# A fused token-mixing and mixture-of-experts kernel: the expert tile table in units of 128 rows, with 65 tiles of 256 rows and ten of 128

## The diff under test

The table counts in units of U = 128 rows. Of each 15 tiles, numbers 7 and 14 have 128 rows, the other 13 have 256. An expert's pairs of units go to the large tiles and its odd unit, if it has one, to a small tile; pairs that are left over are split over small tiles, and odd units over large ones. All engines take the size from the tile's number: the transposed load, the up-projection's columns, GELU, product, high and low part (128 columns each), the down-projection (10 matmuls in place of 20), the weighting, and one scatter in place of two. The semaphore counts of the scatters follow. VectorE's table calculation has 35 operations in place of 19, of which 18 in place of 17 are each waited for, and six copies from PSUM in place of two.

The diff, cut:

```diff
     W, R = 15, 5
+    U = S // 2
+    HALVES = (7, 14)
+    NF, NU = NT // W * (W - len(HALVES)), NT // W * len(HALVES)
     PADROW = E * CAP
     NOWHERE = 1 << 20
+    assert NT % W == 0 and 2 * NF + NU >= 2 * N // U + E - 1 and NF >= 2 * N // S and NU >= E - 2
     assert C == P and KR == 3 and KS == 2 and NG % 2 == 0 and E == 12 and H % T_LEN == 0
 
     xg_d = x.rearrange("b t c -> (b t) c").rearrange("(g j p) c -> g p j c", j=J, p=P)
...
-        tab = sb("tab", [P, 6, E], F32)
+        tab = stat[:, :, :].rearrange("p t k -> p (t k)")[:, 0:6 * 2 * E].rearrange("p (k e) -> p k e", k=6)
...
-        txT = [a[:, n * S:(n + 1) * S].bitcast(F16).rearrange("p (l n) -> p l n", l=2)
-               for a, m in ((hidw, 8), (ctw[:, 4 * H:], W - 8)) for n in range(m)]
+        txT = [a[:, n * S:n * S + (U if c0 + n in HALVES else S)].bitcast(F16).rearrange("p (l n) -> p l n", l=2)
+               for a, c0, m in ((hidw, 0, 8), (ctw[:, 4 * H:], 8, W - 8)) for n in range(m)]
...
+                    step(nc.vector.memset(row(2), 1.0))
+                    link(nc.vector.tensor_scalar(half, own, float(NF), None, ALU.is_ge))
+                    step(nc.vector.tensor_tensor(own_half, own, half, ALU.mult))
+                    step(nc.vector.tensor_scalar(floor1, half, 2.0 * NF, None, ALU.mult))
+                    step(nc.vector.tensor_scalar(rate2, half, 0.5, 0.5, ALU.mult, ALU.add))
+                    step(nc.vector.tensor_scalar(minus, half, -1.0, None, ALU.mult))
+                    step(nc.vector.scalar_tensor_tensor(key2, half, -float(NF + NU), own_up, ALU.mult, ALU.add))
+                    link(nc.vector.scalar_tensor_tensor(key1, half, float(NF), own2, ALU.mult, ALU.add))
+                    link(nc.vector.tensor_tensor(key1, key1, own_half, ALU.subtract))
 
                     dve.wait_ge(cnt_done, 1)
                     link(nc.vector.tensor_copy(counts[:, :], p_cnt))
                     nc.vector.tensor_tensor(padat[:, :], counts[0:1, :], ebase[0:1, :], ALU.add).then_inc(tab_done, 1)
-                    link(nc.vector.tensor_scalar(tabi[:, 0, :], counts[:, :], float(S - 1), None, ALU.add))
-                    link(nc.vector.tensor_scalar(tabi[:, 1, :], tabi[:, 0, :], S.bit_length() - 1, None,
+                    link(nc.vector.tensor_scalar(tabi[:, 0, :], counts[:, :], float(U - 1), None, ALU.add))
+                    link(nc.vector.tensor_scalar(tabi[:, 1, :], tabi[:, 0, :], U.bit_length() - 1, None,
                                                  ALU.logical_shift_right))
-                    link(nc.vector.tensor_copy(row(0), tabi[:, 1, :]))
-                    link(nc.vector.memset(row(2), 1.0))
+                    step(nc.vector.tensor_scalar(tabi[:, 2, :], tabi[:, 1, :], 1, 1, ALU.logical_shift_right,
+                                                 ALU.logical_shift_left))
+                    link(nc.vector.tensor_scalar(tabi[:, 3, :], tabi[:, 1, :], 1, None, ALU.bitwise_and))
+                    link(nc.vector.tensor_copy(row(0), tabi[:, 2:4, :].rearrange("p a e -> p (a e)")))
                     link(nc.vector.tensor_tensor_scan(row(1), row(2), row(0), 0.0, ALU.mult, ALU.add))
-                    link(nc.vector.tensor_tensor(row(3), row(1), row(0), ALU.subtract))
-
-                    link(nc.vector.scalar_tensor_tensor(row(4), row(3), -float(S), ebase[:, :], ALU.mult, ALU.add))
-
-                    link(nc.vector.tensor_scalar(row(5), row(1), tileno[:, 0:1], None, ALU.is_le))
+
+                    step(nc.vector.tensor_tensor(row(3), row(1), row(0), ALU.subtract))
+                    step(nc.vector.tensor_tensor(col(2), every, pairs, ALU.subtract))
+                    link(nc.vector.scalar_tensor_tensor(col(3), rate2, pairs, key2, ALU.mult, ALU.add))
+                    step(nc.vector.scalar_tensor_tensor(row(4), row(3), -float(U), estart[:, :, :].rearrange("p a e -> p (a e)"),
+                                                        ALU.mult, ALU.add))
+                    link(nc.vector.scalar_tensor_tensor(col(4), minus, col(2), key1, ALU.mult, ALU.add))
+                    step(nc.vector.scalar_tensor_tensor(tab[:, 4, E:2 * E], tab[:, 0, 0:E], float(U), tab[:, 4, E:2 * E],
+                                                        ALU.mult, ALU.add))
+                    step(nc.vector.tensor_tensor(col(5), col(4), col(3), ALU.subtract))
+                    link(nc.vector.tensor_scalar(col(6), col(4), pairs, None, ALU.is_lt))
+                    link(nc.vector.scalar_tensor_tensor(col(6), col(4), floor1, col(6), ALU.is_ge, ALU.mult))
+                    link(nc.vector.scalar_tensor_tensor(col(7), col(5), col(6), col(3), ALU.mult, ALU.add))
+
+                    step(nc.vector.tensor_scalar(col(8), col(7), float(U), None, ALU.mult))
+                    link(nc.vector.tensor_scalar(row(5), row(1), col(7), None, ALU.is_gt))
+                    link(nc.vector.scalar_tensor_tensor(row(2), row(3), col(7), row(5), ALU.is_le, ALU.mult))
+                    step(nc.vector.scalar_tensor_tensor(row(5), row(4), col(8), row(2), ALU.add, ALU.mult))
+                    link(nc.vector.tensor_tensor(row(3), row(2), eidx2[:, :, :].rearrange("p a e -> p (a e)"), ALU.mult))
+                    step(nc.vector.tensor_reduce(col(0), row(3), AX.X, ALU.add))
                     link(nc.vector.tensor_reduce(col(2), row(5), AX.X, ALU.add))
-                    link(nc.vector.tensor_scalar(row(2), eidx[:, :], col(2), None, ALU.is_equal))
-                    link(nc.vector.tensor_tensor(row(3), row(2), row(4), ALU.mult))
-                    link(nc.vector.tensor_reduce(col(3), row(3), AX.X, ALU.add))
-
-                    link(nc.vector.scalar_tensor_tensor(col(4), tileno[:, :], float(S), col(3), ALU.mult, ALU.add))
-                    link(nc.vector.tensor_scalar(col(5), tileno[:, :], -float(S), float(PADROW), ALU.mult, ALU.add))
-                    link(nc.vector.tensor_scalar(col(0), col(2), float(E), None, ALU.is_ge))
-                    link(nc.vector.scalar_tensor_tensor(col(1), col(5), col(0), col(4), ALU.mult, ALU.add))
-                    nc.vector.tensor_scalar(col(0), col(2), float(E - 1), None, ALU.min).then_inc(tcol_done, 1)
+                    nc.vector.tensor_scalar(col(1), col(2), float(PADROW), None, ALU.add).then_inc(tcol_done, 1)
...
                 def spread():
                     dve.wait_ge(trow_done, 1)
 
-                    for table_, a in ((tileE, 0), (tileR, P)):
-                        nc.vector.tensor_copy(table_[:, :, :], p_tile[:, a:a + NT].rearrange(
-                            "p (r k) -> p r k", k=W)).then_inc(tab_done, 1)
+                    a, b = HALVES
+                    for table_, at_ in ((tileE, 0), (tileR, P)):
+                        whole = p_tile[:, at_:at_ + NF].rearrange("p (r k) -> p r k", k=W - len(HALVES))
+                        nc.vector.tensor_copy(table_[:, :, 0:a], whole[:, :, 0:a]).then_inc(tab_done, 1)
+                        nc.vector.tensor_copy(table_[:, :, a + 1:b], whole[:, :, a:]).then_inc(tab_done, 1)
+                        nc.vector.tensor_copy(table_[:, :, a:b + 1:b - a], p_tile[:, at_ + NF:at_ + NT].rearrange(
+                            "p (r k) -> p r k", k=len(HALVES))).then_inc(tab_done, 1)
...
+        def size(c):
+            return U if c % W in HALVES else S
+
+        def parts(c):
+
+            return 1 if c % W in HALVES else 2
+
+        def outs(c, n):
+
+            return 16 * parts(c) * n
 
         with nc.Block() as block:
             @block.sync
@@ -1287,15 +1340,15 @@
                 def body(i, c, row, first, last):
                     if not first:
 
-                        sp.wait_ge(t_out[c], 32 * i)
-                    sp.dma_start_transpose(txT[c], sorted_d[bass.ds(row[c], S), 0:C].bitcast(F16)
+                        sp.wait_ge(t_out[c], outs(c, i))
+                    sp.dma_start_transpose(txT[c], sorted_d[bass.ds(row[c], size(c)), 0:C].bitcast(F16)
                                            ).then_inc(tx_in[c], 16)
-                    sp.dma_start(tmeta[:, c, :, :], sorted_d[bass.ds(row[c], S), P:ROW].rearrange(
+                    sp.dma_start(tmeta[:, c, 0:parts(c), :], sorted_d[bass.ds(row[c], size(c)), P:ROW].rearrange(
                         "(h p) r -> p h r", p=P)).then_inc(tm_in[c], 16)
...
                     for bank, off, done in ((p_tg[k], KR + k, tg_done), (p_ta[k], k, ta_done)):
-                        to = bank[:, 0:S]
+                        to = bank[:, 0:size(c)]
...
-                    for h in range(2):
+                    for h in range(parts(c)):
                         to = p_ty[:, h * P:(h + 1) * P]
...
-                    nc.scalar.activation(thl[:, c % R, 0, :, :], thid[:, c % R, :, :], ACT.Copy,
+                    nc.scalar.activation(thl[:, c % R, 0, :, 0:size(c)], thid[:, c % R, :, 0:size(c)], ACT.Copy,
                                          scale=DOWN).then_inc(thi_done, 1)
...
```

(58 more changed lines are left out.)

## The computation

```python
def _geglu(h):
    a, g = jnp.split(h, 2, axis=-1)
    return a * jax.nn.gelu(g, approximate=False)

def _L0_ffn_ref(x, Ws1, bs1, Ws2, bs2, We1, be1, We2, be2, Wr, br):   # x: 8192 rows of 128
    xf = x.reshape(-1, Dm)
    ys = _geglu(xf @ Ws1 + bs1) @ Ws2 + bs2                # shared FFN, hidden 256
    logits = (xf @ Wr + br) / TAU
    top_val, top_idx = jax.lax.top_k(logits, 2)            # 2 of 12 experts for each row
    top_w = jax.nn.softmax(top_val, axis=-1)
    w = jnp.einsum('nke,nk->ne', one_hot(top_idx, E), top_w)
    h = jnp.einsum('nd,edh->enh', xf, We1) + be1[:, None, :]   # 128 -> 768
    yE = jnp.einsum('enh,ehd->end', _geglu(h), We2) + be2[:, None, :]   # 384 -> 128
    yr = jnp.einsum('end,ne->nd', yE, w)
    return (ys + yr).reshape(B, T, Dm)

x = x + _birwkv(_layernorm(x), ctx, ctx, w, u)             # token mixing
x = x + _L0_ffn_ref(_layernorm(x), ...)
```

## The kernel as it stood

| | before |
|---|---|
| time, median of 3 runs | 571.4 us (571.37 to 573.23) |
| profiled execution, its own time | 571.66 us |
| its span in the trace | 569.8 us |
| busy PE, DVE, ACT, POOL | 433.0, 422.1, 319.1, 332.5 us |
| first tile load issued, first up-projection | 283.15, 286.02 us |
| last weighting of output rows in the loop | 527.29 us |
| last sum on VectorE | 561.50 us |
| granted TensorE clock, 295 to 531 us | 1.00 |

### Its profile

How to read it: one execution, slowest core, us unless ns; L and a number is a source line. 1 busy time by engine, 2 the same in 40 slices (tenths; PEclk the granted TensorE clock), 3 DMA queues, 4 the chain that set the end, 5 groups by cost and what they waited for, 6 DMA issues and landing times. The chain is left out here.

```text
span 569.8 us, 15616 instructions
## 1 busy us (share of the span) xinstructions
PE 433.0 (76%) x4814; PEld 357.9 (63%) x4814; DVE 422.1 (74%) x1100; ACT 319.1 (56%) x571; POOL 332.5 (58%) x322
## 2 busy tenths in 40 slices
PE   5696606548536686495799999999999999998940
PEld 1276605438414354363579999899999999997630
DVE  2688989387686865666358888888888888887494
ACT  3374347854337767571156676667676666665300
POOL 5532210777777577777306767676766667888200
PEclk9797955677556887887979999999999999999985
DMA  8950121212242446529134565454443433310499
GB/s 221 275 132 1 27 69 38 85 50 89 90 130 88 125 129 199 158 65 150 42 64 94 88 90 93 93 97 99 79 86 79 92 82 72 69 39 19 180 407 298
DMA packets 115709, 62.44 MB, mean 110 GB/s; under 512 B 67635, under 2 KB 108817, under 8 KB 114608
## 3 DMA queue, kind: packets, MB, share of 16 engines
q1 hardware_dynamic: 106736, 44.51, 32.4%
q0 software_dynamic: 8896, 16.94, 10.3%
HBM read 24.54 MB, written 24.28 MB: 86 GB/s over the span
## 5 line engine op out<-in xcount | busy, mean ns | idle before, releaser
L1464 POOL DMA_INDIRECT expert_out<-dens,ct x150 | 169.4, 1129 | 86.4 <-issue 64.0
L543 POOL DMA_INDIRECT sorted_rows<-rows,slot x128 | 132.3, 1034 | 65.8 <-issue 44.0
L1381 ACT ACTIVATE xn<-p_nd,vcol 128x256 f32<-128x256 f32 x150 | 69.9, 466 | 55.2 <-PE p_nd L1321 54.5
L1424 DVE SCALAR_TENSOR_TENSOR ex<-p_ga,vup,xn 128x256 f32<-128x256 f32 x150 | 72.1, 481 | 21.5 <-ACT xn L1381 13.0
L1337 PE MATMUL p_cy<-region,rows 128*128 x450 | 86.0, 220 | 0.0
L1338 PE MATMUL p_cy<-region,rows 128*128 x450 | 85.6, 219 | 0.0
L1336 PE MATMUL p_cy<-region,rows 128*128 x450 | 84.2, 220 | 1.9 <-DVE dens L1403 1.9
L1413 DVE SCALAR_TENSOR_TENSOR rows<-ex,rows 128x768 f16<-128x768 f32 x75 | 71.9, 958 | 18.2 <-ACT rows L1371 16.2
L1371 ACT ACTIVATE rows<-ex 128x768 f16<-128x768 f32 x75 | 63.2, 843 | 4.8 <-DVE ex L1424 1.6
L1164 PE MATMUL p_xT<-identh,rows 128*128 128x128 f16 x128 | 15.9, 301 | 60.8 <-DVE rows L877 56.0
L1164 PEld LDWEIGHTS p_xT<-identh,rows 128*128 128x128 f16 x128 | 12.5, 138 | 66.9 <-DVE rows L877 59.0
(11 more groups left out here) (309 smaller groups left out, 1265.7 us busy)
## 6 DMA issues: line engine op xcount, KB each, us to landing
region<-expert_out SPq DMA_DIRECT2D x8, 1024.0 KB, 11.6
ct<-in_ctx_dram SPq DMA_DIRECT2D x8, 512.0 KB, 6.1
acc<-in_x_dram SPq DMA_DIRECT2D x8, 512.0 KB, 7.4
rows<-rows SPq DMA_DIRECT2D x8, 512.0 KB, 3.8
out_dram<-acc SPq DMA_DIRECT2D x8, 512.0 KB, 6.0
expert_out<-dens,ct POOLq DMA_INDIRECT x150
wst<-in_L_ffn_We_dram SPq DMA_DIRECT2D x6, 384.0 KB, 4.0
region<-in_L_ffn_We_dram SPq DMA_DIRECT2D x6, 384.0 KB, 3.5
```

The source lines that it names most:

```text
L543: pool.indirect_dma_start(out=sorted_d, out_offset=bass.IndirectOffsetOnAxis(ap=slot[:, k, j, m:m + 1], axis=0), in_=rows[:, k, j, m, :], ...
L1381: nc.scalar.activation(tgl[:, k, :], p_tg[k][:, 0:S], ACT.Gelu, scale=DOWN, bias=vcol[:, bass.ds(e * (2 * KR) + KR + k, 1)]).then_inc(tgl_ ...
L1424: nc.vector.scalar_tensor_tensor(thid[:, c % R, k, :], p_ta[k][:, 0:S], vup[:, bass.ds(e * (2 * KR) + k, 1)], tgl[:, k, :], ALU.add, ALU.m ...
L1464: pool.indirect_dma_start(out=y_d, out_offset=bass.IndirectOffsetOnAxis(ap=tmeta[:, c, h, 1:2].bitcast(U32), axis=0), in_=tyo[:, c % R, h, ...
```

## Expected

TensorE's stream was taken to bound the tile loop: 571.4 - 14.9 (half tiles) + 3.0 (chain stalls) - 0.7 (drain) + 1.6 (table) = 560.4 us. The forecast given was 559.8 us, range 556.5 to 563.0.

## Timing with the edit

Run time stayed within half a per cent, down by 0.33%.

| | before | after |
|---|---|---|
| time, median of 20 runs | 571.84 us | 570.29 us |
| ratio, 95% interval | | 0.9967, 0.9951 to 0.9983 |
| profiled execution, its own time | 571.66 us | 567.24 us |
| its span in the trace | 569.8 us | 565.4 us |
| first up-projection to the end of the last weighting | 286.02 to 527.71: 241.7 us | 283.50 to 524.91: 241.4 us |

The account below looks back on a forecast made before the run.

Parts of the forecast that it names:

- ten half tiles save 1.49 us each: Tile loop on TensorE: 18 + 10 matmuls of 128 columns take 1.62 us against a 3.11 us period; 14.9 us saved.
- TensorE's stream sets the pace: Tile loop: TensorE bounds it, 3.11 us a tile, 1.95 in 18 up-matmuls and 1.16 in 20 down-matmuls.
- the chain of GELU, high part, low part and product: ScalarE and VectorE around half tiles: stalls near 0.2 us two tiles later, about 0.1 in the half tile; 3 us back.
- the table costs about 1.6 us: VectorE ahead of the FFN: one more linked and fifteen more unlinked operations delay the FFN chain by about 1.6 us.
- the drain shrinks by 0.7 us: End of the loop: the last tile is now a half one, with shorter low and high parts; some 0.7 us saved.
- The other side: Tile loop: GELU, split and product chain keeps half tiles near a full period; only table cost left, 573.0 us; slower 0.03.
- The chance of 0.94 for faster: Whole kernel: chance given to the change making it faster, against 0.03 for same and 0.03 for slower.

## Looking back

### Why the prediction was wrong

Point by point:

- That ten half tiles save 1.49 us each, by the pitches of the matmuls, 14.9 us in all: this is the step that failed, as the loop went from 241.7 to 241.4 us. The pitches, the distances from one matmul's start to the next, were right. A matmul of 128 columns started 0.055 us after the one before wherever nothing held it, and with the address instructions taken away and the high and low parts made of one hidden block of three, the tiles took their pitches exactly (2.12, 3.08 and 2.52 us) and the loop 220.7 us, 16.4 below the loop with large tiles and constant experts. But "TensorE's stream sets the pace" was taken to mean the array, and the instructions ahead of it were put at nothing.
- That the chain of GELU, high part, low part and product takes back 0.3 us for each half tile: too small, and its path was incomplete. As told, it began at the first GELU; but the high part also waits for the third product of the same tile, which a small tile behind it doesn't hurry. With constant experts the small tile and the three behind it took 11.63 us where their matmuls need 10.79: 0.84 us lost, and with the split made of one hidden block as well they took 10.80 and the kernel 550.1 us in place of 561.4. In the changed kernel the slow stream hides a part of this loss: there the shorter split alone gave 4.7 us (565.6).
- That the table costs about 1.6 us: this held. VectorE spent 1.75 us more in it, and from its end to the loop's first matmul it was 25.4 us before and 25.5 after, so nothing in these two traces took the 1.75 us up. The loop began 2.5 us sooner all the same, because the table itself began 4.3 us sooner (252.61 against 256.94); over the eight kernels of this study it began at 252.6 to 257.8 us, so one trace of each says nothing about the stretch ahead of it.
- That the drain shrinks by 0.7 us: from the start of the last product to the end of the last weighting it took 4.93 us before (522.78 to 527.71) and 3.94 after (520.97 to 524.91), 1.0 less.
- The other side that was named, half tiles that take nearly a full period, is what came, but through the instruction stream and not, as was said, through the chain; and that its price of 573.0 us came near the 570.3 measured is in part luck, as it was worked out for the other mechanism. The chance of 0.94 for faster came true only by some 2 us.

The gains of the two limits don't add up one by one. Without address instructions small tiles are worth 6.3 us (561.4 against 567.6 with large tiles), with them 1.6 (570.3 against 571.8). With both limits out, the loop has all that the matmuls promise. Each hides part of the other, so the 14.9 us can't be shared out between them. Open: where the measured 1.9 us come from. The end of the loop, from the last tile's first matmul on, gave 1.4 us; the tiles ahead of it cost 1.1 more, and the table 1.75. Neither the table alone nor the shorter split with large tiles was timed.

Could it have been seen ahead of the change? The trace before showed the read-to-read time of 3.1 us and the address instructions on the sequencer, and in the down-projections 59 of the 450 matmuls at L1337, the second of each group of three, started later than the pitch, 2.9 us in all, though they wait for no other engine. With large tiles and the experts made constants not one of them did, and the kernel took 567.6 us against 571.8. The busy shares show nothing of it: TensorE was busy for 50.00 of the 50 us from 400 to 450.

### What to carry to other kernels

Where a loop over tiles takes its addresses from registers, write down a second price for a tile beside its matmuls: the time of the sequencer from one table read to the next, in the smallest tile; here a tile cheaper in columns than in instructions saved nothing. If the two are near each other, cut the address instructions first, and size small tiles afterwards. One address for several matmuls, as the second half of the down-projection has it, would be a way that keeps the result; it was not tried here. And trace a chain between engines from each of its inputs, not from the first alone, when one link of the ring is to be shortened.

### What the runs showed of the hardware

An address instruction (FUSED_REGOPS) lasts 46 ns on TensorE's sequencer, but the stream pays about 0.12 us for it: that is the distance from one start to the next in 959 of 1424 cases in the changed kernel, and in 986 before. In a small tile ten matmuls with seven of them took 0.83 us and the ten behind them, which take their addresses from the same registers with none, 0.56, the array's own pitch. So in this trace it is the instruction that costs, and not the address in a register. In the small tile's second column block the six matmuls with four address instructions and a semaphore instruction took 0.64 us (495.90 to 496.54) against 0.33 by the pitches.

The table read lasts 0.30 us on the sequencer, every tile, and yet leaving it in, with one address instruction, cost nothing (560.05 against 561.36 us without), presumably because matmuls that are already queued cover it once the other address instructions are gone. The Trainium skill, in "Runtime: NRT & Kernel Launch", section "Instruction fetch mechanics", gives about 200 ns for each register that a TENSOR_LOAD fills, of loads that the runtime puts in; this kernel's own TENSOR_LOAD, which reads one entry of its table, took 303 ns as the median of 75.

In the changed kernel's trace a matmul behind an address instruction starts late where the array has caught up with the stream: in the small tile the first block's matmuls still start 0.055 us apart, with their address instructions done ahead, and the delays begin at 495.90 us. The Trainium skill, in "Perfetto Trace Analysis", section "Sequencer Loop", has the sequencer push engine instructions into a queue and run control instructions itself. This trace agrees: the address instructions stand on the sequencer, and the last one of the large tile ahead of the small one starts 0.7 us before its matmul (494.63 and 495.34), while in the small tile it is 0.10 us (497.08 and 497.19).

The matmuls' start-to-start times, 0.109 us for 256 columns and 0.055 to 0.056 for 128 at the granted clock of 1.00, 2.4 GHz, held in all six traces with small tiles once nothing else held them. The Trainium skill, "TensorE: Matmul & The Clock Gate", section "Wait — 56ns, not 53.3ns?", has the columns over 2.4 GHz plus about 2.5 ns, which the traces bear out.
